# A four-layer graph network on one core: the second layer's tiles in two half-units, its second projection in three 16-bit passes

## What was changed

Each unit is cut in two. A period on every engine now holds the first half of tile i (projection, ReLU, layer norm, transposes) and the second half of tile i-1 (second projection, squares, unit rows, their transposes). TensorE does `project1(i)` and `project2(i - 1)` together at the start of a period and `transposes2(i)` and `transposes_n(i - 1)` at its step 5. The second half of the last streamed tile comes behind the stream. The transposed rows and the weight W2 are split into a high and a low 16-bit part, and the second projection is high*high + high*low + low*high in float16 in place of float32; one VectorE operation per tile (`rows_low`) makes the rows' low part, and two operations in layer 0 split the weight.

```diff
@@ late tiles and units: buffers @@
+        w2_hi = w_all[:, 512:768].bitcast(F16).rearrange("p (c d) -> p c d", c=C)
+        w2_lo = w_all[:, 768:1024].bitcast(F16).rearrange("p (c d) -> p c d", c=C)
 def ht_of(i):
-            return ht[i % 2] if i < FIRST_LATE else ht_late[i % 2]
+            rows = (ht[i % 2] if i < FIRST_LATE else ht_late[i % 2]).bitcast(F16)
+            return rows[:, 0:D], rows[:, D:2 * D]
@@ GpSimd @@
                 root_var2(i)
+                if i > 0:
+                    root_norm(i - 1)
                 add_bias(i)
-                root_norm(i)
+            root_norm(FIRST_LATE - 1)
@@ VectorE @@
+                if k == 16:
+                    dve.wait_ge(sem["w2_high"], 1)
+                    nc.vector.tensor_tensor(w2_lo, w[:, 2, :, :], w2_hi, ALU.subtract).then_inc(sem["w2_low"], 1)
+            def rows_low(i):
+                dve.wait_ge(sem["ht2_ready"], i + 1)
+                nc.vector.scalar_tensor_tensor(ht_of(i)[1], ps[:, bank_t(i), 0:D], 0.0, ht_of(i)[0],
+                                               ALU.max, ALU.subtract).then_inc(sem["ht2_low"], 1)
                 residual2(i)
                 if i > 0:
+                    values2(i - 1)
+                normalize2(i)
+                if i > 0:
+                    unit_rows(i - 1)
+                rows_low(i)
+                if i > 0:
                     hnt_low(i - 1)
-                normalize2(i)
-                values2(i)
-                unit_rows(i)
+            values2(FIRST_LATE - 1)
+            unit_rows(FIRST_LATE - 1)
             z_low(NG - 1)
@@ VectorE, attention stage @@
+                if n in late_at["transposes2"]:
+                    rows_low(late_at["transposes2"][n])
@@ ScalarE @@
+                if h == 28:
+                    act.wait_ge(sem["w1_low"], 1)
+                    nc.scalar.activation(w2_hi, w[:, 2, :, :], ACT.Copy).then_inc(sem["w2_high"], 1)
-                nc.scalar.activation(ht_of(i), ps[:, bank_t(i), 0:D], ACT.Relu).then_inc(sem["ht2_ready"], 1)
+                nc.scalar.activation(ht_of(i)[0], ps[:, bank_t(i), 0:D], ACT.Relu).then_inc(sem["ht2_ready"], 1)
                 relu_out1(i)
                 if i > 0:
+                    copy_out2(i - 1)
+                relu_rows2(i)
+                if i > 0:
                     hnt_high(i - 1)
-                relu_rows2(i)
-                copy_out2(i)
+            copy_out2(FIRST_LATE - 1)
             z_high(NG - 1)
@@ TensorE @@
             def project2(i, n=None):
-                pe.wait_ge(sem["ht2_ready"], i + 1)
+                pe.wait_ge(sem["ht2_low"], i + 1)
+                pe.wait_ge(sem["w2_low"], 1)
                 for c in range(C):
-                    last = nc.tensor.matmul(ps[:, bank_2(i), 0:D], ht_of(i)[:, c * P:(c + 1) * P], w[:, 2, c, :],
-                                            start=(c == 0), stop=(c == C - 1))
+                    high, low = (rows[:, c * P:(c + 1) * P] for rows in ht_of(i))
+                    nc.tensor.matmul(ps[:, bank_2(i), 0:D], high, w2_hi[:, c, :], start=(c == 0), stop=False)
+                    nc.tensor.matmul(ps[:, bank_2(i), 0:D], high, w2_lo[:, c, :], start=False, stop=False)
+                    last = nc.tensor.matmul(ps[:, bank_2(i), 0:D], low, w2_hi[:, c, :], start=False, stop=(c == C - 1))
                     if T == starts[i]:
                         project1(i)
-                    if T == starts[i] + 8:
-                        transposes_n(i)
-                    if T == starts[i] + 3:
+                        if i > 0:
+                            project2(i - 1)
+                    if T == starts[i] + 5:
                         transposes2(i)
-                    if T == starts[i] + 5:
-                        project2(i)
+                        if i > 0:
+                            transposes_n(i - 1)
+            project2(FIRST_LATE - 1)
```

More of the change, by code:

```diff
@@ L26 @@
 EDGE_BITS = 63.0
-SEMS = """x_first power_set wide_ready spread wmax0_ready w_loaded w12_loaded b_loaded bias_loaded wmax_part wmax_all p2_clamped p2_masked p2_inv thr_step scaled_w wsc_ready
+SEMS = """w2_high w2_low ht2_low x_first power_set wide_ready spread wmax0_ready w_loaded w12_loaded b_loaded bias_loaded wmax_part wmax_all p2_clamped p2_masked p2_inv thr_step scaled_w wsc_ready
 w1_high w1_low ident_zero ident_f ident_8 ones_set half_set one_set
@@ L1234, in bank_free @@
                 if n is not None:
-                    for kind, done in (("project1", "relu1"), ("transposes2", "ht2_ready"),
+                    for kind, done in (("project1", "relu1"), ("transposes2", "ht2_low"),
                                        ("project2", "val2_ready"), ("transposes_n", "hnt_ready")):
@@ L1255, in transposes2 @@
                 pe.wait_ge(sem["xn2_ready"], i + 1)
-                since(pe, sem["ht2_ready"], i)
+                since(pe, sem["ht2_low"], i)
                 bank_free(n)
```

## What the kernel has to compute

```
N, D = 4096, 256
h = relu(layernorm(x)); x = x + (A @ (h @ W0 + b0)) / deg              # layer 0
h = relu(layernorm(x)); x = x + relu(adj_norm @ (h @ W1))              # layer 1
h = relu(layernorm(x)); y = h @ W2; yn = y / |y|                       # layer 2
x = x + softmax(yn @ yn.T + log(adj + 1e-8)) @ y + bias
h = relu(layernorm(x)); x = x + (inc @ h) / inc.sum(-1)                # layer 3
```

## The kernel as it stood

| | |
|---|---|
| time, median of 3 runs | 1407.0 us (1405.32 to 1407.16) |
| profiled execution's own time | 1407.53 us, its span 1405.4 us |
| mean granted TensorE clock | 0.993, and 1.00 in every window from 363 to 614 us |
| PE busy | 1356.5 us, 97% |
| DVE, ACT, POOL busy | 836.6 (60%), 531.6 (38%), 123.8 us (9%) |
| chain that ended last | 82% on PE |
| last aggregation matmul issued, in the trace | 594.52 us |
| first matmul of the attention's weighted sum | 599.52 us |
| two transposes of 128x128 on TensorE that don't wait | 0.22 us |

### Profiler output for the unedited kernel

One profiled execution on the slowest core, in us unless ns is written; L12 is line 12 of the kernel. 1 busy time (PEld: TensorE's weight loads), 2 busy tenths in 40 slices (PEclk: granted clock), 3 DMA queues, 4 the chain that ended last, 5 costly groups with the idle time before them and its releaser, 6 DMA issues.

```text
span 1405.4 us, 26268 instructions
## 1 busy us (share of the span) xinstructions
PE 1356.5 (97%) x10188; PEld 1025.6 (73%) x10188; DVE 836.6 (60%) x1743; ACT 531.6 (38%) x1239; POOL 123.8 (9%) x193
## 2 busy tenths in 40 slices
PE   4799999989999999999999999999999999999999
PEld 3688888854555555567777777777777777888887
DVE  6798898967343343377668767768777886000000
ACT  3586444735222222244444544544545543000000
POOL 1000000023222222210000000000000000000000
PEclk8999999999999999999999999999999999999999
DMA  9999999720111110100011000010101003222231
GB/s 233 260 324 291 367 401 377 292 65 16 60 61 45 61 54 7 55 29 16 31 39 31 31 31 24 31 39 31 31 24 39 23 24 121 83 88 86 83 83 31
DMA packets 52810, 141.16 MB, mean 100 GB/s; under 512 B 7632, under 2 KB 16848, under 8 KB 52688
## 3 DMA queue, kind: packets, MB, share of 16 engines
q1 hardware_dynamic: 50288, 137.39, 30.4%
q10 hardware_dynamic: 2400, 2.10, 0.4%
HBM read 118.49 MB, written 20.97 MB: 99 GB/s over the span
## 4 chain that ended last, share of the span: by engine, by line
PE 82%; DVE 10%; ACT 2%; DMA 2%; issue 2%; POOL 1%; SPq 1%; DVEq 0%; ACTq 0%; POOLq 0%
PE ps L1306 15%; PE ps L1307 15%; PE ps L1320 11%; PE ps L1173 7%; PE ps L1174 7%; PE ps L1211 5%; PE ps L1212 5%; PE ps L1337 4%; PE ps L1356 4%; PE ps L1368 4%; PE ps L1267 2%; DVE ring L620 1%; DMA acc<-in_adj 1%; POOL small L520 1%; PE ps L1259 1%
## 5 line engine op out<-in xcount | busy, mean ns | idle before, releaser
L1174 PE MATMUL ps<-val_lo,ring 128*128 128x256 f16 x1024 | 226.0, 273 | 0.0
L1173 PE MATMUL ps<-val_hi,ring 128*128 128x257 f16 x1024 | 225.9, 273 | 0.0
L1306 PE MATMUL ps<-acc,ring 128*128 128x256 f16 x1024 | 225.9, 271 | 0.0
L1307 PE MATMUL ps<-acc,ring 128*128 128x256 f16 x1024 | 225.8, 273 | 0.0
L1211 PE MATMUL ps<-ring,acc 128*128 128x512 fp8e4 x512 | 195.1, 381 | 3.7 <-DVE acc L754 3.6
L1320 PE MATMUL ps<-hnt 128*128 128x512 f16 (+3 forms) x864 | 196.3, 363 | 0.0
L1212 PE MATMUL ps<-ring,acc 128*128 128x512 fp8e4 x512 | 195.1, 381 | 0.0
L620 DVE STREAM_TRANSPOSE ring<-acc 128x1024 uint8<-128x1024 uint8 x128 | 151.5, 1219 | 27.5 <-DMA acc<-in_adj 27.2
L1116 ACT ACTIVATE ring<-ring 128x512 f16<-128x512 f32 (+2 forms) x133 | 79.3, 596 | 227.5 <-DVE ring L878 227.2
L878 DVE SCALAR_TENSOR_TENSOR ring<-ring,ps 128x512 f32<-128x512 fp8e4 (+2 forms) x133 | 85.8, 645 | 119.1 <-PE ps L1356 119.1
L1306 PE MATMUL ps<-val_hi,hs 128*128 128x257 f16 x534 | 146.1, 274 | 0.6 <-DVE hs L859 0.6
(11 more groups left out here) (154 smaller groups left out, 2063.4 us busy)
## 6 DMA issues: line engine op xcount, KB each, us to landing
acc<-in_adj SPq DMA_DIRECT2D x256, 256.0 KB, 7.8
ring<-at_dram SPq DMA_DIRECT2D x56, 512.0 KB, 3.9
at_dram<-ring SPq DMA_DIRECT2D x32, 512.0 KB, 8.7
ring<-at_dram SPq DMA_DIRECT2D x64, 256.0 KB, 2.8
xs<-in_x SPq DMA_DIRECT2D x12, 256.0 KB, 11.7
out<-xs ACTq DMA_DIRECT2D x14, 128.0 KB, 3.6
out<-xs SPq DMA_DIRECT2D x14, 128.0 KB, 2.9
xs<-in_x SPq DMA_DIRECT2D x8, 128.0 KB, 3.0
```

The source lines that it names most:

```text
L1173: nc.tensor.matmul(ps[:, k % 8, 0:D + 1], lhs, val_hi0[:, t, 0:D + 1], start=(t == 0), stop=False)
L1174: last = nc.tensor.matmul(ps[:, k % 8, 0:D], lhs, val_lo0[:, t, :], start=False, stop=(t == NB - 1))
L1306: nc.tensor.matmul(ps[:, bank, 0:n], lhs, hi[:, t, 0:n], start=start, stop=False)
L1307: return nc.tensor.matmul(ps[:, bank, 0:D], lhs, lo[:, t, :], start=False, stop=stop)
```

## Measured

New time over old: 0.987, so faster.

| | before | after |
|---|---|---|
| time, median | 1406.7 us (4 runs, 1405.3 to 1407.2) | 1388.1 us (4 runs, 1387.6 to 1388.6) |
| ratio | | 0.987 (95%: 0.9858 to 0.9882) |
| span of the profiled execution | 1405.4 us | 1386.4 us |
| first aggregation matmul, 64 steps ahead of the stream | 297.8 us | 298.7 us |
| last aggregation matmul of the stream | 594.5 us | 574.2 us |

The 256 steps of the aggregation, 64 ahead of the stream and its 192, are 21.3 us shorter (296.7 to 275.4). The stretch from its last aggregation to the first weighted sum is 1.5 us longer (5.0 to 6.5). Attention from there to layer 3 takes 576.8 us in both and layer 3 takes 225.5. What comes before the aggregation is 0.9 us longer. That is 18.9 us less, against 19.0 in the spans and 18.6 in the medians.

A forecast was written before the change was run, and what follows sets the result against it. TensorE was taken to bound the stream; 6 us from the projection plus 13 from the waits less 2 behind the stream made 17, so 1390 us, 8 in 10 between 1384 and 1398.

The forecast's parts named there:

- The waits bring 13 us: TensorE in the stream: 0.55 us lost per 8.44 us period, 15 us in all, mostly ahead of step 3's transposes; 13 gained.
- refilling the pipeline: Stream: what the pipeline needs to fill again after waits, left out of the 7.5 us in the table of waits.
- 0.9 us of VectorE work: VectorE work put ahead of the normalised rows, which get over 2 us more by step 5; their waits should go.
- The eviction's wait: TensorE's one wait of 1.8 us for the aggregation's eviction in the stream; claimed to stay in part.
- The projection brings 6 us: Second projection on TensorE: float32 costs 0.86 us, six float16 matmuls 0.66; 0.2 us in each of 32 units, 6 us.
- The four late units: Late units, counted in the projection's 32: claimed to gain and lose little.
- 2 us are lost behind the stream: Last second projection, copy and squares precede the last eviction on ScalarE and VectorE; attention's first weighted sum waits, about 2 us.
- The low part and the queue on VectorE will not make new waits: VectorE in the stream: the added low-part operation has more than a step and a projection to finish.
- VectorE's queue: Rival: second projection waits some 0.8 us every period, attention's start loses 4 us more; 1412 us, chance of slower 0.03.

## Afterwards

### Why the prediction was right

The prediction was 1390 us (1384 to 1398), faster; it measured 1388.1, a ratio of 0.987 (0.9858 to 0.9882). Its sum was 6 us from the projection, 13 from the waits and 2 lost behind the stream. In the traces TensorE's work in the stream fell by 6.6 us (0.65 of it only moved behind the stream) and the waits by 14.7; 1.5 us were lost behind the stream and 0.9 ahead of the aggregation, 18.9 in all.

**The main cause.** The stream of layer 1, where TensorE was the bound, lost 15.7 us to waits. 13.7 us of it came because TensorE took the transposes of the normalised rows before they were ready: it stood still 0.32 us for them in 19 of the 28 periods and 0.55 to 0.75 us in the other nine. The change moves the transposes later and loses 1.0 us in all. With that one place moved from step 3 to step 4 of a unit (a step is four aggregation matmuls, 0.86 us) and nothing else changed, the kernel took 1394.4 us against 1406.2, and all 28 waits were gone. With the two half-units alone and the projection in float32 it took 1394.4 us too, with 0.9 us lost.

**"The waits bring 13 us": right in kind, sized low.** I took it from the length of a period, 8.44 us, less TensorE's own work, 7.9 us; the list of waits alone, 7.5 us, would have given half. The prediction put the difference down to refilling the pipeline. That was only 1.7 us (0.06 after each wait); 4.6 us more are 0.16 us of each wait that the list does not count, as it begins at the drawn end of the matmul ahead. The stream's lost time fell by 14.7 us. The prediction had also counted 0.9 us of VectorE work against the rows' new room of 2 us; it did not delay them at all (3.73 us after the first projection's start, 3.74 before). The eviction's wait, which I had left in part, fell from 1.8 to 0.6 us.

**"The projection brings 6 us": right.** Float32 took 0.86 us, six float16 matmuls 0.66. With the passes alone and the old places the stream was 5.9 us shorter and the kernel took 1400.5 us; added to the half-units they shortened it by 5.7. The four late units, which the prediction's 32 units took in, gave nothing visible: attention took 576.8 us with either. The Trainium skill, "FP8 and Floating Point Precision", section "TensorE Precision Notes", counts four passes through the array for float32. The traces agree in the cost: a projection's two float32 matmuls of 256 columns take 0.86 us, and three float16 passes do the same in 0.66, three quarters. They are recorded as four matmuls, and not as eight.

**"2 us are lost behind the stream": right.** The prediction had the last second projection, its copy and its squares stand ahead of the last eviction, for which the attention waits. From the last aggregation to the first weighted sum it took 5.0 us before and 6.5 after, and the last eviction ended 3.0 us after that aggregation before and 4.5 after: the same 1.5 us. The projection itself is 0.65 of them.

**"The low part and the queue on VectorE will not make new waits": right, and this is what the two half-units are for.** I had named VectorE's queue as the way to a slower kernel. In the change the rows are ready 1.9 us and their low part 0.7 us or more before TensorE needs them, but for less in the first period (1.2 and 0.5) and for the low part of the last tile, which is ready only just before its projection. With one tile in flight that room isn't there. With the passes and the places at steps 4, 5 and 8 the stream lost 9.1 us, 0.23 us ahead of the second projection in a period, and the kernel took 1393.6 us beside 1387.8 for the change. With the transposes of the rows at step 4, the projection at 6 and the unit rows' transposes at 9 it lost 8.1 us and took 1397.8: in eight periods the aggregation's eviction (four times) or the last tile's unit rows (four times) held up the next tile's residual on VectorE. So one moved place brings 13.6 us of the stream's 21.3. The second tile in flight alone adds 2.0 (221.2 to 219.2; 0.9 of it is the float32 projection that moves behind the stream), and the passes on top 5.7 (to 213.5). With one tile in flight, the transposes at step 4 and the projection at 5, adding the passes left the stream 1.0 us longer instead (221.2 to 222.2).

What the prediction did not see is that a change of one number would bring most of the gain.

What stays open: two sets of places were tried for one tile in flight, not all, and none with another order on VectorE; a better one may exist. The 0.9 us by which the aggregation began later was not followed. In the profiled executions it begins between 294 and 299 us without a pattern that fits a change in them.

### What to carry to other kernels

When the engine that bounds a stage waits a little in every round, first compare when it asks for its operand with when that is ready; here TensorE stood still 0.3 to 0.75 us, less than one step of the schedule (0.86 us), and moving one pair of transposes by one step was worth 12 us. Size such a loss by the length of a period less the engine's own work, not by the list of waits, which showed 9.3 of 15.7 us in one kernel and 1.8 of 9.1 us in another. Putting two tiles in flight paid here once the next saving shortened the period and lengthened the serial chain of one tile, as the three passes did.

### What the runs showed of the hardware

The list of waits has a blind side. A matmul of 512 columns starts every 0.22 us and is drawn 0.38 us long, and a wait is counted only from the drawn end of the matmul ahead. In the kernel before:

```profile
554.98 0.38 PE L1212 MATMUL ps<-ring,acc 128*128 128x512 fp8e4 x1
555.52 0.44 PE L1259 MATMUL ps<-ident_f,misc 128*128 128x128 f32 x2 [0.16 <-DVE misc L808]
555.80 0.38 PE L1211 MATMUL ps<-ring,acc 128*128 128x512 fp8e4 x1
```

The transposes start 0.54 us after the matmul ahead where 0.22 is the step, 0.32 us late, and 0.16 is listed; the next matmul starts 0.28 us after them, 0.06 more than when they don't wait. In the kernel with one tile in flight and the passes, the stalls of 0.23 us ahead of the second projections stood in no line of the list. They showed in the starts and in the chain.

VectorE's scaling of the unit rows became slower though its operands did not change. After the change (ns min/median/max, first and last start us):

```profile
L839 DVE TENSOR_SCALAR hs<-hs,small x27: 847/851/854, 370.6 to 571.3; 128x256 f32<-128x256 f32 x27
L839 DVE TENSOR_SCALAR ring<-ring,small x5: 344/345/352, 577.1 to 642.5; 128x256 f32<-128x256 f32 x5
```

Before the change:

```profile
L825 DVE TENSOR_SCALAR hs<-hs,small x27: 352/353/496, 368.5 to 587.6; 128x256 f32<-128x256 f32 x27
```

In the stream of the change it starts within 0.03 us of GpSimd's addition of the bias (L528, 0.72 us, in the timeline above) and takes 0.85 us; in the five units behind, it runs apart from that and takes 0.35. Before, it runs apart from all GpSimd work in 22 of 27 and takes 0.35 there, and in the other five it runs beside GpSimd's addition to the matrix and takes 0.49:

```profile
552.01 1.79 POOL L491 TENSOR_TENSOR ring<-ring,ident 128x128 fp8e4<-128x128 fp8e4 x4
552.07 0.49 DVE L825 TENSOR_SCALAR hs<-hs,small 128x256 f32<-128x256 f32 x1 [0.44 <-POOL small L529]
```

It goes with the schedule: 0.85 in all 27 with the two half-units and the float32 projection, 0.35 or 0.49 with one tile in flight and the passes. The addition of the bias keeps its 0.72 us. It cost nothing here, as VectorE had time. The Trainium skill, "SBUF — State Buffer", section "Who interferes with whom", says that VectorE in a two-port mode and GpSimd hold a shared pair of ports exclusively, and that the second to come is blocked until the first ends. The trace agrees in which one suffers; no row shows the mode that the scaling runs in. Blocked for the whole 0.70 us that were left of the addition it would have taken about 1.05 us, an estimate; the measured 0.85 is less, and GpSimd's spans in a profile are rough.
